# Writing out two steps of ScalarE's loop in a quantised network, with narrower waits for the normalisation factors

## The chip, the cores and the metric

The kernel runs on one core of a Trainium2 chip. The metric is the time on the device in microseconds (us); the median of several runs counts. One execution was recorded by the profiler; its timeline is counted from its first instruction.

## The reference, cut to what matters

The network has two layers on an image batch `x` of 16 x 16 x 16 pixels with 192 channels, 4096 tokens in all: a convolutional mixer, a quantised two-layer network, an attention with relative positions, and a mixture of experts. The change touches the quantised network only:

```python
def _L0_ffn_ref(x0, w1, b1, alpha_w1, alpha_a1, w2, b2, alpha_w2, alpha_a2):
    xq = _quant_act(x0, alpha_a1)            # round(clip(x0 / mean(alpha_a1), -8, 7))
    wq1 = _quant_w(w1, alpha_w1)
    x1 = jnp.einsum('bsd,hd->bsh', xq, wq1)
    x1 = x1 * alpha_w1 * alpha_a1.mean() + b1
    x1 = jax.nn.gelu(x1, approximate=False)
    x1 = jnp.clip(x1, -10.0, 10.0)
    hq = _quant_act(x1, alpha_a2)
    wq2 = _quant_w(w2, alpha_w2)
    x2 = jnp.einsum('bsh,dh->bsd', hq, wq2)
    return x2 * alpha_w2 * alpha_a2.mean() + b2
...
t = t + _L0_ffn_ref(_ln_t(t), ...)           # _ln_t: (v - mean) / sqrt(var + 1e-5) over 192 channels
```

## The kernel before, in words

The tokens lie as 32 tiles of 128, in `CHUNKS` = 8 chunks of `CT` = 4 tiles. The quantised network goes through the chunks in eight steps, and each engine has its own hand-written order of them; semaphores join the orders.

**Factors (GpSimd).** VectorE takes mean and variance of each tile while it adds the convolution's output (L1049 to L1056). GpSimd makes the factors for two chunks at a time in `ffn_norm(k)`: from the moments of chunks 2k and 2k+1 the scale `f_scale` (L661, L663) and the shift `f_move` (L666), and then it counts `f_shift` up by one. Its order is `ffn_norm(0)`, the output bias, the low parts of later weights, `ffn_norm(1)`, `ffn_norm(2)`, `ffn_norm(3)`. So `f_shift` at 2 covers chunks 0 to 3, and at 4 all eight.

**A step of chunk n on ScalarE** (`ffn_step`): `ffn_normalise(n + 1)`, four activations (L1407) that scale and shift the next chunk's tiles into `xqf`; then for the six hidden tiles a GELU out of PSUM (L1424), each when TensorE has filled it (`f_h`), the first of each three also when VectorE has emptied the same buffer of the step before (`f_hl`); after the fourth one activation over the first three tiles that scales and rounds them (L1429, `f_hr`); and last `ffn_transposed(n + 1)` (L1413), the copy of the next chunk's transposed rows out of PSUM. A normalisation has two conditions: `f_shift`, and that VectorE has rounded the chunk before out of `xqf` (`f_round`). Where n is a plain number `ffn_normalise` waits for the count that this chunk reads, `n // 2 + 1`. In a loop n is a register value, and it waits for nothing, so the kernel waits ahead of the loop for all four counts (L1441).

**VectorE's step n** (`ffn_step`): round and clip the next chunk (L965, L972), from the third step on the statistics of the next layer for the chunk that was finished (L1011, L1020), the two limits of the first half of the hidden values (L985 to `hqa`, L991 to `hq`), the scaling of the previous chunk's output (L998, `ys`), rounding of the second half (L978), adding the output to x (L1004), the limits of the second half.

**TensorE's step n** (`ffn_step`): six hidden tiles (L1688) into a ring of four PSUM banks, so that tile m of a step waits for the GELU of four tiles before; the first half of the previous chunk's output (L1699, L1701), the transposes of the next chunk (L1679), the second half of the output. Steps 0 and 7 are written out, steps 1 to 6 are a loop of three passes.

Behind the network, the attention's inputs begin with products at L1753 and relative positions at L1837; VectorE's `hqa` and `hq` of step 7 come just ahead.

Of the kernel before, what the change touches and what calls it, by code (L numbers as in the profile page):

```python
# [28 lines left out]
CHUNKS = TILES // CT  # L29
# [31 lines left out]
def flat(ap):  # L61

    names = [f"a{i}" for i in range(len(ap.shape) - 1)]
    return ap.rearrange(f"p {' '.join(names)} -> p ({' '.join(names)})")
# [48 lines left out]
def past(engine, semaphore, count):  # L113

    if not isinstance(count, int) or count > 0:
        engine.wait_ge(semaphore, count)
# [18 lines left out]
def build(nc, a, out, qk_rows):  # L135
    ctx = ExitStack()
    with ctx:
# [669 lines left out]
        def _(dve):  # L807
# [290 lines left out]
            def inputs(it, following, first=False):  # L1098
# [36 lines left out]
                for j in range(REL_UNIT, UNITS):  # L1135
                    d, m, half = (j - REL_UNIT) // 4, (j - REL_UNIT) // 2 % 2, j % 2
                    dve.wait_ge(i_hi, it * (UNITS - 4) + j - 3)
                    src, dst = rel_views(in_ring[IN_BANK[j]], rel[:, d, 1, m, :], d, half)
                    _, high = rel_views(in_ring[IN_BANK[j]], rel[:, d, 0, m, :], d, half)
                    dve.tensor_tensor(dst, src, high, ALU.subtract).then_inc(i_drained, 1)  # L1140
                    if not following:
                        first_maximum(j)
                    elif j in (REL_UNIT + 3, REL_UNIT + 4):
                        low_parts(n_hi, it * 2 + 4, 1, in_T[1], n_lo, j == REL_UNIT + 3, j == REL_UNIT + 4)
# [171 lines left out]
        def _(act):  # L1316
# [84 lines left out]
            def ffn_normalise(n):  # L1401
                if isinstance(n, int):
                    act.wait_ge(f_shift, n // 2 + 1)
                past(act, f_round, n)
                for t in range(CT):
                    at_t = bass.ds(n * CT + t, 1)
                    last = act.activation(xqf[:, t, :], flat(x[:, at_t, :]), ACT.Identity, scale=f_scale[:, at_t],  # L1407
                                          bias=f_move[:, at_t])
                last.then_inc(f_scaled, 1)

            def ffn_transposed(n, u):
                act.wait_ge(f_tp, n + 1)
                act.activation(flat(xqT[:, u, :, :]), T[u][0:HALF, :].bitcast(BF16), ACT.Copy).then_inc(f_xqT, 1)  # L1413

            def ffn_step(n, u, following):
                if following:
                    ffn_normalise(n + 1)
                else:
                    normalise(0, 0)
                for m in range(HT):  # L1420
                    if m % 3 == 0:
                        past(act, f_hl, 2 * n + m // 3 - 1)
                    act.wait_ge(f_h, n * HT + m + 1)
                    act.activation(hid[:, m, :], bank[(2 * u + m) % 4], ACT.Gelu, bias=b1[:, m:m + 1],  # L1424
                                   scale=s1[:, m:m + 1]).then_inc(f_gelu, 1)
                    if m == 3:

                        act.wait_ge(f_gelu, n * HT + 3)
                        act.activation(flat(hid[:, 0:3, :]), flat(hid[:, 0:3, :]), ACT.Identity, scale=act2[:, 1:2],  # L1429
                                       bias=magic[:, 0:1]).then_inc(f_hr[0], 1)  # L1430
                if following:
                    ffn_transposed(n + 1, 1 - u)
                else:
                    high_parts(n_tp, 1, 0, in_T[0], n_hi)
# [3 lines left out]
            ffn_normalise(0)  # L1438
            ffn_transposed(0, 0)
            ffn_step(0, 0, True)  # L1440
            act.wait_ge(f_shift, 4)  # L1441
            with act.Fori(0, CHUNKS // 2 - 1, 1) as it:
                for u in range(2):
                    ffn_step(it * 2 + u + 1, 1 - u, True)

            def high_parts(ready, n, u, banks, done, first=True, rest=True):

                if first:
                    act.wait_ge(ready, n)
                    act.activation(T1[:, u, :], banks[0], ACT.Copy)  # L1450
                if rest:
                    act.activation(T2[0:REST, u, :], banks[1][0:REST, :], ACT.Copy).then_inc(done, 1)

            def normalise(n, u):
                act.wait_ge(n_shift, n + 1)
                if not (isinstance(n, int) and n < 2):
                    act.wait_ge(n_tp, n - 1)
                for t in range(CT):
                    at_t = bass.ds(n * CT + t, 1)
                    last = act.activation(xn[:, u, t, :], flat(x[:, at_t, :]), ACT.Identity, scale=ln_rstd[:, at_t],  # L1460
                                          bias=ln_shift[:, at_t])
                last.then_inc(n_norm, 1)
# [122 lines left out]
        def _(pe):  # L1585
# [186 lines left out]
            def maximum(b, third, o, h):  # L1772

                for batch, (_, _, first, _) in enumerate(BATCHES):
                    if h == first:
                        pe.wait_ge(operands[batch][o], (third + 1) * BATCH)
                if not (isinstance(b, int) and b == 0 and h < 2):
                    pe.wait_ge(m_drained, b * HEADS + h - 1 if h else b * HEADS - 1)
                for qt in range(2):
                    last = pe.matmul(m_ring[h % 2][:, qt * PX:(qt + 1) * PX], qa[0:QROWS, o, h, qt * P:(qt + 1) * P],  # L1780
                                     ka[0:QROWS, o, h, :], start=True, stop=True)
                last.then_inc(m_filled, 1)
# [333 lines left out]
```

## Time and profile before

| what | value |
|---|---|
| three runs, median (lowest to highest) | 732.42 us (731.65 to 736.4) |
| profiled execution, as timed | 730.8 us |
| its span, first to last instruction | 729.0 us |
| mean granted TensorE clock | 0.978 of full speed |
| busy: TensorE, VectorE, ScalarE, GpSimd | 676.8, 507.6, 450.0, 314.8 us |

Engines are named PE (TensorE's matmuls), PEld (its weight loads), DVE (VectorE), ACT (ScalarE), POOL (GpSimd) and SP (SyncE). L1407 is line 1407 of the kernel. An arrow in a row reads "written from": `xqf<-x,f_move,f_scale`. A row's bracket gives the idle time ahead of it and what ended that. A clock of 1.00 is 2.4 GHz, of 0.50 is 1.2 GHz.

### The profile page before, as it was taken

Reading aid. Unit: us, or ns where it says so; the run is one execution under the profiler, and the core shown is the slowest. Engines: PE = TensorE matmul, PEld = TensorE weight load, DVE = VectorE, ACT = ScalarE, POOL = GpSimd, SP = SyncE. Lnnn points to the kernel's source line nnn. Section 1 sums busy time; section 2 is a strip of 40 time slices with the busy share of each in tenths; the row PEclk is TensorE's granted clock in tenths of the full one; section 3 lists DMA queues with packets and bytes.
Section 4 is the critical chain, followed back from the end, with each engine's and each line's share of the span. In section 5 each row is a group of like instructions: output and inputs, shape, how many; then the busy total and the mean of one; then the engine's idle time right before and its main releaser. Section 6 shows DMA issues by size and latency. Waiting matters only on the chain.

```text
span 729.0 us, 17428 instructions
## 1 busy us (share of the span) xinstructions
PE 676.8 (93%) x6083; PEld 440.9 (60%) x6083; DVE 507.6 (70%) x1254; ACT 450.0 (62%) x812; POOL 314.8 (43%) x420
## 2 busy tenths in 40 slices
PE   7998686698987999999999999999999999999997
PEld 4877354466676566666666556565555665666654
DVE  5888799988888788888888554555555555556443
ACT  5765799956763767677777754545454544454442
POOL 6528326663776334444331033433334343434332
PEclk9989799999999999999999999999999999999999
DMA  8600000026578444444442000000000000000000
GB/s 236 147 1 1 0 1 0 0 49 204 174 223 249 135 129 126 135 121 112 116 115 56 5 1 1 23 1 23 1 22 0 22 0 22 0 5 16 0 24 22
DMA packets 58250, 45.92 MB, mean 63 GB/s; under 512 B 6415, under 2 KB 50255, under 8 KB 58195
## 3 DMA queue, kind: packets, MB, share of 16 engines
q1 hardware_dynamic: 56380, 40.99, 19.7%
q0 software_dynamic: 1824, 4.33, 2.1%
q8 instruction: 27, 0.44, 0.2%
q14 instruction: 19, 0.16, 0.1%
HBM read 28.40 MB, written 15.73 MB: 61 GB/s over the span
## 4 chain that ended last, share of the span: by engine, by line
PE 62%; DVE 18%; issue 6%; ACT 6%; DMA 4%; POOL 2%; SPq 1%; DVEq 1%; ACTq 0%; POOLq 0%
PE S L1962 12%; PE Z L1994 9%; PE S L1994 7%; PE Z L1877 4%; PE T L1780 4%; DMA qa<-negm 4%; PE S L1753 3%; PE S L1865 3%; DVE mx L1077 2%; PE Z L1753 2%; PE S L1650 2%; PE S L1999 2%; PE S L1837 2%; PE S L1888 1%; POOL turned L718 1%
## 5 line engine op out<-in xcount | busy, mean ns | idle before, releaser
L794 POOL TENSOR_TENSOR hl<-hf,hh 128x512 f16<-128x512 f32 x96 | 111.0, 1157 | 197.7 <-ACT hh L1564 197.7
L1077 DVE TENSOR_REDUCE mx<-T 128x2 f32<-128x512 f32 x192 | 124.9, 688 | 23.7 <-PE T L1780 23.1
L1564 ACT ACTIVATE hh<-hf 128x512 f16<-128x512 f32 x96 | 60.5, 630 | 81.5 <-DVE hf L1280 81.5
L1962 PE MATMUL S<-wdown,hh 128*128 128x192 f16 x744 | 86.9, 246 | 0.0
L1527 ACT ACTIVATE prob<-S 128x512 f32<-128x512 f32 x128 | 72.4, 592 | 22.6 <-PE S L1865 21.3
L1994 PE MATMUL S<-T,wgu 128*128 128x512 f16 x336 | 79.4, 379 | 0.2
L1994 PE MATMUL Z<-T,wgu 128*128 128x512 f16 x336 | 79.6, 379 | 0.0
L1780 PE MATMUL T<-ka,qa 112*128 112x256 f16 x384 | 74.5, 275 | 2.9 <-DVE mx L1077 1.5
L1280 DVE TENSOR_TENSOR hf<-Z,sg 128x512 f32<-128x512 f32 x48 | 33.0, 687 | 53.2 <-ACT sg L1560 52.9
L1962 PEld LDWEIGHTS S<-wdown,hh 128*128 128x128 f16 x744 | 63.1, 98 | 8.4 <-issue 5.9
L1280 DVE TENSOR_TENSOR hf<-S,sg 128x512 f32<-128x512 f32 x48 | 33.1, 690 | 50.2 <-ACT sg L1560 50.2
L1560 ACT ACTIVATE sg<-Z 128x512 f32<-128x512 f32 x48 | 28.4, 592 | 52.0 <-PE Z L1994 44.9
L1865 PE MATMUL S<-qa,ka 124*128 124x256 f16 x256 | 49.6, 277 | 6.4 <-DMA qa<-negm 6.4
L1994 PEld LDWEIGHTS S<-T,wgu 128*128 128x128 f16 x336 | 32.0, 98 | 38.1 <-DVE hf L1280 3.4
L1994 PEld LDWEIGHTS Z<-T,wgu 128*128 128x128 f16 x336 | 30.4, 97 | 38.7 <-issue 8.9
L1271 DVE SCALAR_TENSOR_TENSOR x<-S,comb,x 128x192 f32 (+1 forms) x92 | 34.2, 413 | 26.5 <-PE S L1962 26.3
L1877 PE MATMUL Z<-prob,Vb 128*17 128x256 f32 x768 | 50.8, 382 | 0.3 <-ACT negm L1468 0.2
L1962 PE MATMUL S<-wdown,hl 128*128 128x192 f16 x372 | 51.0, 246 | 0.0
L1780 PEld LDWEIGHTS T<-ka,qa 112*128 112x128 f16 x384 | 34.9, 98 | 15.0 <-DVE mx L1077 6.1
L1688 PE MATMUL S<-xqT,wq 96*128 96x512 bf16 x96 | 27.2, 408 | 14.8 <-ACT xqT L1413 8.0
L1560 ACT ACTIVATE sg<-S 128x512 f32<-128x512 f32 x48 | 28.5, 594 | 19.9 <-PE S L2000 14.0
L1527 ACT ACTIVATE prob<-Z 128x512 f32<-128x512 f32 x64 | 37.8, 590 | 2.4 <-PE Z L1865 2.0
(287 smaller groups left out, 1442.6 us busy)
## 6 DMA issues: line engine op xcount, KB each, us to landing
qk_rows<-qk SPq DMA_DIRECT2D x12, 512.0 KB, 5.0
qk_rows<-rel SPq DMA_DIRECT2D x8, 512.0 KB, 3.7
qa<-qk_rows SPq DMA_DIRECT2D x32, 128.0 KB, 2.8
qa<-qk_rows SPq DMA_DIRECT2D x16, 256.0 KB, 3.5
x<-in_x SPq DMA_DIRECT2D x8, 384.0 KB, 5.5
out<-x SPq DMA_DIRECT2D x7, 384.0 KB, 2.6
qk_rows<-rel SPq DMA_DIRECT2D x8, 256.0 KB, 4.5
qa<-qk_rows SPq DMA_DIRECT2D x32, 64.0 KB, 2.7
```

The costliest lines, as they stand in the source:

```text
L794: gp.tensor_tensor(hl[:, e % 2, m, :], hf[:, m, :], hh[:, e % 2, m, :], ALU.subtract).then_inc(h_lo, 1)
L1077: dve.tensor_reduce(mx[:, o, :, h], m_ring[h % 2].rearrange("p (t k) -> p t k", t=2), AX.X, ALU.max).then_inc(m_drained, 1)
L1280: dve.tensor_tensor(hf[:, m, :], g_ring[j % 2][1], sg[:, j % 2, :], ALU.mult).then_inc(g_drained, 1)
L1527: act.activation(prob[:, i, :], s_ring[i % 3], ACT.Exp, scale=HD ** -0.5).then_inc(s_drained, 1)
L1560: act.activation(sg[:, j % 2, :], g_ring[j % 2][0], ACT.Silu).then_inc(g_silu, 1)
L1564: act.activation(hh[:, e % 2, m, :], hf[:, m, :], ACT.Copy).then_inc(h_hi, 1)
L1753: last = pe.matmul(dst, lhsT, rhs, start=(n == 0), stop=(n == len(parts) - 1))
L1780: last = pe.matmul(m_ring[h % 2][:, qt * PX:(qt + 1) * PX], qa[0:QROWS, o, h, qt * P:(qt + 1) * P], ka[0:QROWS, o, h, :], start=True, stop ...
L1865: last = pe.matmul(s_ring[h % 3][:, kt * PX:(kt + 1) * PX], ka[0:SROWS, o, h, kt * P:(kt + 1) * P], qa[0:SROWS, o, h, :], start=True, stop ...
L1877: last = pe.matmul(z_bank[h % 4 * 2 * HD:h % 4 * 2 * HD + HD + 1, 0:PX], Vb[:, o, kt, h, :], prob[:, h, kt * PX:(kt + 1) * PX], start=(kt ...
L1962: last = pe.matmul(d_bank[half][:, t * C:(t + 1) * C], h[:, e % 2, m, tok], wdown[:, w, e, m, :], start=(k == m == 0), stop=(k == 2 and m ...
L1994: last = pe.matmul(g_ring[j % 2][k], wgu[:, w, cols], t[:, u, :], start=(fresh and i == 0), stop=(not fresh and i == 3))
```

## The change

ScalarE's steps 1 and 2 are written out ahead of its loop with plain numbers for n. Each thereby waits inside `ffn_normalise` for the count it reads, which for chunks 2 and 3 is two. The wait for four counts stands behind them, ahead of the loop, which now runs two passes (steps 3 to 6) instead of three. Nothing of any other engine's order is changed.

```diff
             ffn_normalise(0)
             ffn_transposed(0, 0)
             ffn_step(0, 0, True)
+            for n in (1, 2):
+                ffn_step(n, n % 2, True)
             act.wait_ge(f_shift, 4)
-            with act.Fori(0, CHUNKS // 2 - 1, 1) as it:
+            with act.Fori(1, CHUNKS // 2 - 1, 1) as it:
                 for u in range(2):
                     ffn_step(it * 2 + u + 1, 1 - u, True)
```

## Rows read from the trace of the kernel before

**Rows 1.** The page's busy times, whole span (us, share, instructions).
```profile
PE 676.8 (93%) x6083; PEld 440.9 (60%) x6083; DVE 507.6 (70%) x1254; ACT 450.0 (62%) x812; POOL 314.8 (43%) x420
```

**Rows 2.** Windows around the network: length, busy us per engine, clock, DMA share.
```profile
79.52:86.02 6.50, 3.92 (x16) 1.47 (x16) 5.61 (x13) 2.19 (x4) 4.22 (x5) 0.70 0.00 0
86.02:146.12 60.10, 42.24 (x328) 26.42 (x329) 52.67 (x127) 59.86 (x90) 27.95 (x36) 0.95 0.00 1
```

**Rows 3.** Waits from 60 to 130: us in total, times, longest us.
```profile
ACT xqf L1407 <- POOL f_move L666: 4.3, 1, 4.3
...
DVE hqa L985 <- ACT hid L1429: 3.3, 1, 3.3
...
DVE xqb L965 <- ACT xqf L1407: 2.6, 1, 2.6
```

**Rows 4.** The chain that ended last, from 55 to 126: start, us, what.
```profile
85.41 0.21 POOL f_move L666
...
92.20 1.03 DVE hqa L985
```

**Rows 5.** Timeline of ScalarE: start, us, instruction, count, idle before.
```profile
80.70 1.01 ACT L1413 ACTIVATE xqT<-T 96x1024 bf16<-96x1024 bf16 x1
86.02 1.86 ACT L1407 ACTIVATE xqf<-x,f_move,f_scale 128x192 f32 x4 [4.30 <-POOL f_move L666]
87.78 2.76 ACT L1424 ACTIVATE hid<-S,b,s 128x512 f32<-128x512 f32 x4
90.43 1.66 ACT L1429 ACTIVATE hid<-hid,magic,act 128x1536 f32<-128x1536 f32 x1
...
93.32 1.02 ACT L1413 ACTIVATE xqT<-T 96x1024 bf16<-96x1024 bf16 x1
94.22 1.87 ACT L1407 ACTIVATE xqf<-x,f_move,f_scale 128x192 f32 x4
```

**Rows 6.** Timeline of GpSimd: the second and the fourth f_move.
```profile
72.53 0.20 POOL L666 TENSOR_TENSOR f_move<-f_tmp,f_scale 128x8 f32<-128x8 f32 x1
...
85.41 0.20 POOL L666 TENSOR_TENSOR f_move<-f_tmp,f_scale 128x8 f32<-128x8 f32 x1
```

**Rows 7.** Timeline of VectorE around steps 0 and 1.
```profile
78.20 0.36 DVE L972 TENSOR_SCALAR xq<-xqb 128x768 bf16<-128x768 bf16 x1
...
83.60 1.02 DVE L985 TENSOR_SCALAR hqa<-hid,qlim 128x1536 bf16<-128x1536 f32 x1
84.65 0.62 DVE L991 TENSOR_SCALAR hq<-hqa,qlim 128x1536 bf16<-128x1536 bf16 x1
...
92.20 1.02 DVE L985 TENSOR_SCALAR hqa<-hid,qlim 128x1536 bf16<-128x1536 f32 x1 [3.27 <-ACT hid L1429]
...
93.79 1.02 DVE L998 TENSOR_TENSOR ys<-Z,s 128x384 f32<-128x384 f32 x2
```

**Rows 8.** Timeline of TensorE in step 1.
```profile
81.77 3.27 PE L1688 MATMUL S<-xqT,wq 96*128 96x512 bf16 x8 [1.58 <-ACT xqT L1413]
88.60 1.89 PE L1688 MATMUL S<-xqT,wq 96*128 96x512 bf16 x4 [3.55 <-ACT hid L1424]
90.28 0.37 PE L1699 MATMUL Z<-b_rows,bias_ones 128*128 128x192 bf16 x1
...
92.45 0.61 PE L1679 MATMUL T<-identb,xq 128*96 128x128 bf16 x8
92.90 0.25 PE L1699 MATMUL Z<-b_rows,bias_ones 128*128 128x192 bf16 x1
```

**Rows 9.** VectorE's groups by line, 92.0 to 141.9: busy us, mean ns | idle before.
```profile
L985 DVE TENSOR_SCALAR hqa<-hid,qlim 128x1536 bf16<-128x1536 f32 x12 | 12.1, 1008 | 3.3 <-ACT hid L1429 3.3
...
L1018 DVE MEMSET carry<- 128x1 f32 x6 | 0.4, 59 | 0.7 <-DVE bnst L1011 0.7
```

**Rows 10.** Windows of TensorE's clock, columns as in rows 2.
```profile
78.70:82.10 3.40, 1.12 (x11) 0.71 (x11) 3.30 (x12) 3.01 (x4) 0.95 (x2) 1.00 0.00 0
82.10:92.37 10.27, 6.72 (x26) 3.27 (x24) 4.19 (x7) 6.35 (x10) 3.27 (x4) 0.50 0.00 0
92.37:95.80 3.43, 3.17 (x32) 2.26 (x30) 3.40 (x6) 3.43 (x7) 0.00 (x0) 1.00 0.00 0
```

**Rows 11.** Timeline of TensorE in the attention's inputs: a stop without a releaser.
```profile
171.10 0.66 PE L1837 MATMUL S<-turned,wrel 128*128 128x64 f16 x17 [2.08 <-issue]
```

## The prediction

> **What bounds the kernel now.** The place of the change decides what it can be worth, so I read the stage before the engines' totals. TensorE is busy for 676.8 us of the span [rows 1], which suggests that only TensorE's work counts. The stage table says otherwise for the stage touched: from 86.02 to 146.12 us ScalarE is busy for 59.86 of 60.10 us and VectorE for 52.67, while TensorE has 42.24 [rows 2]. The quantised network runs on ScalarE and VectorE, and TensorE waits for both. In the 6.50 us just ahead of that stage ScalarE has only 2.19 us of work [rows 2]. That is the hole to look at.
>
> The list of waits names it: ScalarE's normalisation waits once, for 4.3 us, for GpSimd's f_move at L666, and VectorE then waits 2.6 us for ScalarE's normalised rows and 3.3 us for its rounded hidden values [rows 3]. The chain that ended last runs exactly there: GpSimd's last f_move at 85.41, and then VectorE's hqa at 92.20 [rows 4]. ScalarE's timeline shows the hole: its copy of the transposed chunk 1 starts at 80.70 and lasts 1.01, and its next instruction starts at 86.02 [rows 5]. What that instruction reads, the scale and shift of chunk 2, was written by the f_move at 72.53; the one at 85.41 makes those of chunks 6 and 7 [rows 6]. The wait is for four counts of f_shift where two are read.
>
> **The change part by part.**
>
> *Removed: the wait for the fourth count ahead of step 1.* The new waits, for two counts, were satisfied at 72.53 + 0.20 = 72.73 [rows 6]. Chunk 2 also waits until VectorE has rounded chunk 1, which comes ahead of the clip at 78.20 [rows 7]. So the four normalisations can follow the copy directly. In steady state they start 94.22 - 93.32 = 0.90 after it [rows 5], which puts them at 80.70 + 0.90 = 81.60 instead of 86.02: ScalarE starts step 1 by **4.42 us** earlier.
>
> *What is late next, step by step.* Every event of step 1 on ScalarE is shifted by 4.42 unless another engine holds it.
> - The hidden tiles: TensorE starts chunk 1's tiles at 81.77 and does four in 3.27 us, at half clock, some 0.82 each [rows 8]. The first GELU is due at 87.78 - 4.42 = 83.36 [rows 5]; its tile is there at 82.6, and each later GELU (0.69 or less) meets a tile that is ready or a few tenths short. The fourth is due near 85.4, with its tile at 85.04.
> - The fourth GELU also overwrites what VectorE must have taken from step 0: the hqa that starts at 83.60 and takes 1.02 [rows 7], done at 84.62. That holds nothing.
> - VectorE ends step 0 at 84.65 + 0.62 = 85.27 [rows 7] and takes its rounding and clip of chunk 2 then, as their input is ready at 83.5. Next it needs ScalarE's rounded hidden values of step 1: these start at 90.43 - 4.42 = 86.01 and take 1.66, so VectorE's hqa moves from 92.20 to 92.20 - 4.42 = 87.78 [rows 5, 7]. That is the link the chain uses [rows 4].
> - From 92.20 on VectorE has no hole: over 92.0 to 141.9 its hqa line has 3.3 us idle ahead of it, all of it the wait that ends at 92.20, and no line has more than 0.7 besides [rows 9]. So a VectorE that starts 4.42 earlier ends the stage 4.42 earlier, given that ScalarE feeds it at the same distance, which it does, as it is full too [rows 2].
>
> *Kept, and now free: the wait for four counts, moved ahead of step 3.* ScalarE reaches it after two more steps of 94.22 - 86.02 = 8.20 us each, near 81.60 + 16.4 = 98.0, and the count is there at 85.61 [rows 5, 6]. It costs nothing; its cover is 12 us. Only GpSimd being over 12 us later would undo that.
>
> *Added: two steps written out instead of passes of the loop.* The same 24 activations, with constant addresses. No instruction of another engine moves past another, no DMA is issued by the part touched, and what ScalarE has behind the waits is the same as before. The index arithmetic of the first pass disappears; it lies beside 59.86 us of work in 60.10 [rows 2], so I take nothing for it (bound from above: all 0.24 of idleness in that stage).
>
> *TensorE's clock.* Between 82.10 and 92.37 it ran at half clock, having worked 1.12 of the 3.40 us before [rows 10]. Where ScalarE is earlier, TensorE's work must fit between. From 85.04 it has two hidden tiles and the first half of chunk 0's output, 92.45 - 88.60 = 3.85 us at half clock [rows 8], so at worst they end at 88.89, then eight transposes of chunk 2 (92.90 - 92.45 = 0.45 at full clock, 0.9 at half) [rows 8], to 89.8; ScalarE wants these at 93.32 - 4.42 = 88.90. Then follows the second output half, 92.45 - 90.28 = 2.17 at half clock [rows 8], to 91.96, and VectorE wants it at 93.79 + 0.47 - 4.42 = 89.84 [rows 7]. So if the clock stays down throughout, VectorE loses 91.96 - 89.84 = 2.1 us; if it returns in the course of the hidden tiles, nothing. In the trace it came back with TensorE running without a break from 88.60; in the changed kernel the break between 85.04 and 88.60 is gone, so it can return earlier. I take the end at nothing, which is the nearer.
>
> *Sum.* 4.42 us gained, bounds 2.3 (clock down throughout) to 4.7 (with the 0.24), less 0 for all the rest. After 146.12 no engine works by a fixed time: the DMA share is 0.00 from 79.52 to 146.12 [rows 2], so no transfer is in flight that would refuse to move, and all that follows is released by this stage. Against the profiled execution (span 729.0 us, 730.8 as timed) that is 726.4. The median of the runs shown, 732.42, is 1.6 above that execution, so I forecast 732.42 - 4.42 = **728.0 us**, 0.6% less.
>
> A measurement of this kernel can tell about 1%, some 7.3 us, from no change; the forecast lies inside that.
>
> **The rivals.**
>
> *A: TensorE at half clock takes the wait over.* Worked out above: ScalarE waits for the transposes and VectorE for the second output half, and 2.1 of 4.42 is given back: 732.42 - 2.3 = 730.1. For it: the half-clock stretch of 10.27 us [rows 10]. Against it: TensorE now has unbroken work where it had a break.
>
> *B: the gain is swallowed, or the change doesn't do what it says.* Either something not seen holds step 1 (ScalarE would still stand until 85.6), or the later stages give the time back: 732.4. For it: the attention stages wait on transfers, and a stage's start often shifts within such waits. Against it: each other condition of the normalisation is dated above and lies before 81.6 [rows 5 to 7], and no transfer is under way.
>
> *C: slower, by ScalarE's loops.* The written-out steps make ScalarE's code longer, and the code of its four later loops lies elsewhere than before. If a jump back then had to wait for its code, the price is that of the one such stop which the trace shows: TensorE stood 2.08 us for no releaser at 171.10 [rows 11]. ScalarE's loops jump back 1, 1, 3 and 2 times after the change; with all seven on the path, 14.6 us is lost, and 732.42 + 14.6 - 4.42 = 742.6. It decides from the third on (3 x 2.08 = 6.2 against 4.42). Against it: three passes of the loop touched lie in a stretch where ScalarE is idle for 0.24 us in all [rows 2]. The Trainium skill (Runtime: NRT & Kernel Launch, Instruction fetch mechanics) has the rule behind this: a taken branch to code outside the window of pages on hand must fetch it first. No stop of that kind stands on ScalarE in this trace.
>
> **How the numbers follow.** Forecast 0.68, A 0.16, B 0.12, C 0.04. The range: at the top it takes in A (730.1) and most of the way to B, to 731.5; at the bottom the forecast, less the 0.24, less what the clock can vary elsewhere. The runs of before lie between 731.65 and 736.4, and I allow 1.7 us below the forecast: 726.0. What is left out is half of B, C and the tail of the forecast. Faster by over 1% (under 725.1) would need 2.9 us beyond the sum: 0.04, the forecast's tail. Slower by over 1% (over 739.7) needs six of C's stops on the path, 6 x 2.08 - 4.42 = 8.1: 0.02, and 0.01 for a disturbed measurement. Within 1%: 0.93.
>
> **What would show it right or wrong.** Right: no wait of ScalarE for f_move; its first normalisation of chunk 2 at 81.6 and VectorE's hqa at 87.8; no hole on VectorE after that; the stage's end, the first product of the attention inputs (146.12 now), at 141.7. A shows as a wait of VectorE's ys for TensorE near 90; B as ScalarE waiting at 81.7 for another releaser, or as an attention stage longer by 4 us; C as idle stretches of ScalarE at its jumps, ended by no releaser. A ScalarE start at 81.6 with the stage ending later than 144 would prove the sum wrong.

## The result, and the profile after

The changed kernel takes 725.5 us (median of 16 runs, 723.01 to 729.94), the kernel before 731.46 beside it (16 runs, 727.64 to 736.4). The ratio is 0.9915, with a 95% interval from 0.9895 to 0.9936: **6.2 us less, between 4.7 and 7.7**, or 0.85%. I had forecast 4.42 us less, 728.0, within 726.0 to 731.5. The gain has the direction that I had forecast, but it is larger, and the median lies 0.5 below the range. Of the 2.5 us between 728.0 and 725.5, 1.0 is the base: I started from 732.42, the median of three runs, and sixteen give 731.46. The other 1.5 is gain that the sum does not hold. Medians leave out runs that lie more than 1.5% above the fastest of their kernel; there are such runs only of the kernels cut short, further below.

The profiled execution of the changed kernel took 728.35 us and has a span of 726.6, only 2.4 below before's 729.0. That one execution lies above its kernel's median, and before's 730.8 below its own. So the profile is read here for where things moved, and the medians for how much.

The list of waits, from 60 to 130 us; the columns are the engine, what waits, its releaser, the sum of us, the count and the longest:

```profile
ACT xqT L1413 <- PE T L1681: 6.2, 2, 5.9
...
DVE hqa L985 <- ACT hid L1429: 1.7, 1, 1.7
```

The first line is ScalarE's copies waiting for TensorE's transposes; its 5.9 belongs to chunk 0, and was 6.4 before. ScalarE's wait for f_move (4.3) and VectorE's wait for the normalised rows (2.6) are gone, and VectorE's wait for the rounded hidden values shrank from 3.3 to 1.7 [rows 3]. ScalarE's timeline shows why, with GpSimd's two `f_move` below it:

```profile
79.97 1.01 ACT L1413 ACTIVATE xqT<-T 96x1024 bf16<-96x1024 bf16 x1
80.88 1.86 ACT L1407 ACTIVATE xqf<-x,f_move,f_scale 128x192 f32<-128x192 f32 x4
82.63 2.88 ACT L1424 ACTIVATE hid<-S,b,s 128x512 f32<-128x512 f32 x4
85.41 1.65 ACT L1429 ACTIVATE hid<-hid,magic,act 128x1536 f32<-128x1536 f32 x1
...
88.68 1.02 ACT L1413 ACTIVATE xqT<-T 96x1024 bf16<-96x1024 bf16 x1 [0.28 <-PE T L1681]
```

```profile
71.81 0.20 POOL L666 TENSOR_TENSOR f_move<-f_tmp,f_scale 128x8 f32<-128x8 f32 x1
...
84.68 0.40 POOL L666 TENSOR_TENSOR f_move<-f_tmp,f_scale 128x8 f32<-128x8 f32 x1
```

The normalisation of chunk 2 follows the copy of chunk 1 after 0.91, where before it stood until 86.02 [rows 5]. It no longer cares for the `f_move` at 84.68. In this execution everything up to that copy came 0.73 earlier than in before's (79.97 against 80.70), a difference of the convolution ahead of it that the change has no part in. So each time below has 0.73 added before it is laid beside the prediction.

VectorE's timeline, and its groups over 87.0 to 137.2 (the last column is the idle time ahead of them):

```profile
87.17 1.02 DVE L985 TENSOR_SCALAR hqa<-hid,qlim 128x1536 bf16<-128x1536 f32 x1 [1.68 <-ACT hid L1429]
88.22 0.62 DVE L991 TENSOR_SCALAR hq<-hqa,qlim 128x1536 bf16<-128x1536 bf16 x1
88.76 0.55 DVE L998 TENSOR_TENSOR ys<-Z,s 128x384 f32<-128x384 f32 x1
89.83 0.56 DVE L998 TENSOR_TENSOR ys<-Z,s 128x384 f32<-128x384 f32 x1 [0.53 <-PE Z L1703]
```

```profile
L985 DVE TENSOR_SCALAR hqa<-hid,qlim 128x1536 bf16<-128x1536 f32 x12 | 12.1, 1008 | 1.7 <-ACT hid L1429 1.7
...
L998 DVE TENSOR_TENSOR ys<-Z,s 128x384 f32<-128x384 f32 x12 | 6.2, 550 | 0.5 <-PE Z L1703 0.5
```

The link of the chain that stood at 92.20 [rows 4] stands at 87.17, or 87.90 after the 0.73. One small hole is new: `ys` waits 0.53 for the second half of TensorE's output. The windows say why (length of the window; then busy us of PE, PEld, DVE, ACT, POOL; then the granted clock):

```profile
77.70:81.00 3.30, 1.06 (x10) 0.50 (x8) 3.23 (x12) 3.30 (x5) 0.58 (x1) 0.98 0.00 0
81.00:87.60 6.60, 6.56 (x22) 3.18 (x23) 4.70 (x8) 6.60 (x10) 3.84 (x5) 0.50 0.00 0
87.60:91.00 3.40, 3.35 (x35) 2.56 (x33) 2.84 (x5) 3.12 (x7) 0.00 (x0) 0.99 0.00 0
```

TensorE is granted half clock (1.2 GHz) for 6.60 us, after 3.30 us in which it worked 1.06, and is busy for 6.56 of them. Before, the half-clock stretch was 10.27 us long and held the break that ScalarE's stop made [rows 8, 10]. That the hole comes from the clock is read from these rows and not tested by a run of its own; it is also not in every execution, as the profiles below show. TensorE's timeline shows the break gone, and the first product of the attention's inputs at the end:

```profile
81.04 5.30 PE L1690 MATMUL S<-xqT,wq 96*128 96x512 bf16 x12 [1.58 <-ACT xqT L1413]
86.13 0.37 PE L1701 MATMUL Z<-b_rows,bias_ones 128*128 128x192 bf16 x1
...
88.03 0.61 PE L1681 MATMUL T<-identb,xq 128*96 128x128 bf16 x8
...
141.71 5.08 PE L1755 MATMUL S<-T,wqkv 128*128 128x512 f16 x15 [2.47 <-DVE T L1091]
```

The six hidden tiles of step 1 follow each other from 81.04 on, the output's first half at once behind them, and the transposes of chunk 2 run back at full speed. The first product moved from 146.12 to 141.71 [rows 2], or to 142.44 after the 0.73: 3.68 us in this pair of profiles.

### The profile page after: what moved, and what is told of

Read it like the earlier page. It is cut to its first block, busy times and chain, and to the rows that moved or that the text cites. A ratio compares the mean times of both kernels' runs of the same rounds, so it can differ in the third digit from the quotient of the medians.

```text
span 726.6 us, 17399 instructions
## 1 busy us (share of the span) xinstructions
PE 678.0 (93%) x6083; PEld 441.6 (61%) x6083; DVE 507.6 (70%) x1254; ACT 450.2 (62%) x812; POOL 315.5 (43%) x420
## 4 chain that ended last, share of the span: by engine, by line
PE 62%; DVE 14%; ACT 7%; issue 6%; DMA 5%; POOL 3%; SPq 1%; DVEq 1%; POOLq 0%; ACTq 0%
PE S L1964 12%; PE Z L1996 9%; PE S L1996 7%; PE Z L1879 4%; PE T L1782 4%; DMA qa<-negm 4%; PE S L1755 3%; PE S L1867 3%; POOL turned L718 2%; DVE mx L1077 2%; PE Z L1755 2%; PE S L1652 2%; PE S L2001 2%; PE S L1839 2%; PE S L1890 1%
## 5 line engine op out<-in xcount | busy, mean ns | idle before, releaser
L742 POOL TENSOR_TENSOR carry_g<-negone 128x1 f32<-128x1 f32 x16 | 3.0, 186 | 85.0 <-PE Z L1879 84.9
```

## The experiments

All ratios are against the kernel before, run on the same chip beside the experiment.

### Which of the two edits is it?

**The steps written out, the old wait kept.** The edit, against the changed kernel:

```diff
+            act.wait_ge(f_shift, 4)
             for n in (1, 2):
                 ffn_step(n, n % 2, True)
-            act.wait_ge(f_shift, 4)
```

> The changed kernel with the wait for four counts put back ahead of the two written-out steps, so that only the writing out is left of the change. Theory W (the gain is the wait's alone, one microsecond at the end for each microsecond that ScalarE no longer waits): the time of the kernel before, 731.5 us within 0.8. Rival U (the writing out itself saves what the prediction missed, 6.1 measured less 4.4 predicted): about 1.6 faster than before, 729.9. Rival C (TensorE's clock, held down by the stop, costs the rest): as W, 731.5, with the stop and the long half-clock stretch still there.

Measured: 731.18 us, ratio 0.9986 [0.9961, 1.0012]. ScalarE's wait and VectorE's timeline in its profile:

```profile
ACT xqf L1407 <- POOL f_move L666: 3.7, 1, 3.7
...
DVE ys L998 <- PE Z L1703: 0.9, 1, 0.9
```

```profile
95.43 1.02 DVE L985 TENSOR_SCALAR hqa<-hid,qlim 128x1536 bf16<-128x1536 f32 x1 [3.26 <-ACT hid L1429]
```

The stop is back, VectorE waits 3.26 us for the rounded hidden values as before [rows 3], and the time is that of the kernel before. VectorE's `ys` has its hole of 0.9 here too, so that hole is nothing that the changed wait brought. By the times alone the writing-out may still be worth something: the interval goes from 2.9 us less to 0.9 more and holds the 1.6 of U. The profile speaks against it: from the copy of chunk 1 to the first product of the attention's inputs this kernel takes 66.20 us, the kernel before 65.42.

**The loop kept, the wait alone changed.** Against the kernel before:

```diff
-            act.wait_ge(f_shift, 4)
+            act.wait_ge(f_shift, 2)
             with act.Fori(0, CHUNKS // 2 - 1, 1) as it:
                 for u in range(2):
                     ffn_step(it * 2 + u + 1, 1 - u, True)
+                act.wait_ge(f_shift, 4)
```

> The kernel before with its loop of three passes kept, a wait for two counts ahead of it and the wait for four at the end of each pass, so that only the narrower wait is left of the change. W and C: the time of the changed kernel, 725.5 us within 0.8. U: 1.6 above it, 727.1.

Measured: 725.98 us, ratio 0.9912 [0.988, 0.9945], the same as the changed kernel, and no wait for f_move. VectorE:

```profile
91.47 1.02 DVE L985 TENSOR_SCALAR hqa<-hid,qlim 128x1536 bf16<-128x1536 f32 x1 [1.58 <-ACT hid L1429]
...
93.06 1.02 DVE L998 TENSOR_TENSOR ys<-Z,s 128x384 f32<-128x384 f32 x2
```

Within these intervals the wait is the whole gain. In the profiles the loop costs nothing either: from the copy of chunk 1 to the first product it is 61.01 us here and 61.74 in the changed kernel. The profiled execution reached the copy of chunk 1 only at 84.38, so its 91.47 is to be read from there: `hqa` starts 7.09 after that copy, against 7.20 in the changed kernel (87.17 - 79.97) and 11.50 before (92.20 - 80.70) [rows 5, 7]. Here `ys` has no hole.

### Does the end move with the stop, one for one?

**The kernel before, its last factors later by GpSimd's idle products.** Three products on buffers that are free then stand ahead of the last factors; their results are not used:

```diff
                 gp.wait_ge(f_mv, 2 * k + 2)
+                if k == 3:
+                    gp.wait_ge(qkv_ready, 2)
+                    gp.wait_ge(wq_ready, 1)
+                    for scratch in (stage, w1s, w2s):
+                        gp.tensor_tensor(scratch[:, :, :], scratch[:, :, :], scratch[:, :, :], ALU.mult)
```

> The kernel before with three extra products on GpSimd (rows of weights that nobody reads any more) ahead of the factors of chunks 6 and 7, some 8 to 9 us, so that ScalarE's wait for the fourth count grows from 4.3 to about 12 to 13 us. W: the end moves by what the wait grows, one for one: 731.5 + 8.5 = 740.0. If a microsecond of this wait is worth more than one at the end, as 6.1 measured for 4.4 predicted would have it (1.4 for one): 731.5 + 11.8 = 743.3. U: one for one as well.

Measured: 739.31 us, ratio 1.0102 [1.006, 1.0145], or 7.5 us more. The stop grew by 7.7 us, from 4.3 [rows 3] to

```profile
ACT xqf L1412 <- POOL f_move L671: 12.0, 1, 12.0
```

So a longer stop reaches the end about in full, within an interval of 4.4 to 10.6 us.

**Shorter stops.** The kernel with the loop kept and the new wait gets a second wait ahead of its loop, for one of GpSimd's earlier steps on the last factors: `act.wait_ge(f_steps, 11)` (the scale's input is there) or `act.wait_ge(f_steps, 10)` (one step earlier).

> The loop kept as in the kernel before, with the narrower wait, and ahead of it a wait for the second of GpSimd's three steps towards the last factors: ScalarE stands some 3.1 us instead of 4.4 or none. W, one for one: 725.8 + 3.1 = 728.9. If the stop costs more than its length because of the clock (6.5 for 4.4): 725.8 + 4.6 = 730.4.

> As the one before, waiting only for the first of the three steps: ScalarE stands some 0.5 us. W: 726.3. C: the same within 0.5, as TensorE then has no longer break and its clock is that of the changed kernel, half-clock time some 29 us.

Measured: 732.44 us, ratio 1.0011 [0.9984, 1.0039], and 729.26, 0.9961 [0.9927, 0.9994]. Their stops were

```profile
ACT xqf L1407 <- POOL f_tmp L661: 3.4, 1, 3.4
```

```profile
ACT xqf L1407 <- POOL f_tmp L659: 1.0, 1, 1.0
```

Both came out slower than I had written. Counted from 6.3 us below before, where the changed kernel and the one with the loop kept lie, stops of 1.0, 3.4, 4.3 and 12.0 us cost 3.4, 7.1, 6.3 and 13.8 us, each uncertain by some 2.5. By these figures having a stop costs about two us beyond its length, and that part does not grow with it. But the figure hangs on the base: counted from 5.4 us, the mean gain of the four kernels without the stop that are named at the end, it is one to two us, and the uncertainty is as large. The profiles do not show such a surcharge in the network: from the copy of chunk 1 to the first product the two short stops take 62.1 and 64.7 us, where the kernels without the stop take 61.2 on average, so the network pays 0.9 and 3.5 us for stops of 1.0 and 3.4.

### Is the cover of the moved wait real?

**The changed kernel with the same idle products.**

> The changed kernel with the three extra products on GpSimd ahead of the factors of chunks 6 and 7, which made them 7.7 us later in the kernel before and cost it 7 us. The prediction says that the moved wait for four counts has a cover of 12 us: no wait of ScalarE for f_move, and the time of the changed kernel, 725.8 us within 0.8. If the cover were smaller than the delay, up to 7 us slower.

Measured: 731.75 us, ratio 1.0003 [0.9977, 1.003]: slower than the changed kernel by 6, though ScalarE never waits for f_move. VectorE's and GpSimd's timelines show another cause:

```profile
83.15 2.34 DVE L996 TENSOR_SCALAR hq<-hqa,qlim 128x1536 bf16<-128x1536 bf16 x1
85.42 3.50 DVE L983 TENSOR_SCALAR hid<-hid,act 128x1536 f32<-128x1536 f32 x1
88.95 2.74 DVE L990 TENSOR_SCALAR hqa<-hid,qlim 128x1536 bf16<-128x1536 f32 x1
```

```profile
82.29 2.79 POOL L662 TENSOR_TENSOR stage<-stage 128x1152 f32<-128x1152 f32 x1 [2.93 <-DVE f_mvs L1061]
85.04 3.06 POOL L662 TENSOR_TENSOR w1s<-w1s 96x1536 f32<-96x1536 f32 x1
88.06 2.82 POOL L662 TENSOR_TENSOR w2s<-w2s 128x1152 f32<-128x1152 f32 x1
```

VectorE's `hq`, `hid` and `hqa` take 0.62, 1.01 and 1.01 elsewhere; beside the products they take 2.34, 3.50 and 2.74. My probe hurt VectorE. In the kernel before, the same products made the same instructions as long (2.34, 3.50 and 2.74), but VectorE was through with them before ScalarE's stop ended, so they cost nothing there. Here they are on the path: from the copy of chunk 1 to the first product it is 67.83 us instead of 61.2. So this was no test of the cover, and I made another.

**The changed kernel, its last factors late with no work added.** One wait on GpSimd, until VectorE is done with the first half of step 1's hidden values:

```diff
             ffn_norm(2)
+            gp.wait_ge(f_hl, 3)
             ffn_norm(3)
```

> The changed kernel with GpSimd's last factors held back by a wait for VectorE's third limit step (some 88.8 us), without extra work on GpSimd: the last f_move ends near 93 instead of 85, still ahead of ScalarE's third step at some 97.8. The prediction's cover of 12 us: the time of the changed kernel, 725.8 within 0.8. If the cover is less: ScalarE waits for f_move and the time rises.

Measured: 726.01 us, ratio 0.9943 [0.9916, 0.9971]. The last factors are now made 7.7 us later, and nobody waits for them:

```profile
92.37 0.85 POOL L666 TENSOR_TENSOR f_move<-f_tmp,f_scale 128x8 f32<-128x8 f32 x1
```

The cover holds. This profile also reached the copy of chunk 1 at the very time of before's (80.71 against 80.70), so it is the one to lay beside before's without an offset. ScalarE, then VectorE, then TensorE at the start of the attention's inputs and of its scores:

```profile
80.71 1.01 ACT L1414 ACTIVATE xqT<-T 96x1024 bf16<-96x1024 bf16 x1
81.61 1.86 ACT L1408 ACTIVATE xqf<-x,f_move,f_scale 128x192 f32<-128x192 f32 x4
83.37 0.77 ACT L1425 ACTIVATE hid<-S,b,s 128x512 f32<-128x512 f32 x1
```

```profile
87.79 1.02 DVE L986 TENSOR_SCALAR hqa<-hid,qlim 128x1536 bf16<-128x1536 f32 x1 [1.57 <-ACT hid L1430]
...
89.43 1.01 DVE L999 TENSOR_TENSOR ys<-Z,s 128x384 f32<-128x384 f32 x2
```

```profile
141.94 3.40 PE L1756 MATMUL S<-T,wqkv 128*128 128x512 f16 x15 [2.46 <-DVE T L1092]
...
229.90 0.58 PE L1868 MATMUL S<-qa,ka 124*128 124x256 f16 x2 [3.36 <-DMA qa<-negm]
```

The first product moved from 146.12 to 141.94, by 4.18. Its fifteen matmuls take 3.40, at full clock, where before's profile had them at 5.08, for the most part at half. The span is 723.3 against 729.0: 5.7 less, 4.18 of it earned in the network and the rest behind it.

### Where does the part beyond the stop's length come from?

**The changed kernel, TensorE kept busy through step 0's end.** Eleven idle matmuls around the transposes of chunk 1, into the unused half of a bank:

```diff
                 else:
+                    pe.wait_ge(c_res, B - 2)
+                    fill(3)
                     next_transposes()
+                    fill(8)
```

> The changed kernel with eleven extra matmuls of TensorE in the two idle stretches around the transposes of chunk 1, into a PSUM bank that is free then; they add work whose result is overwritten. If they keep TensorE at full clock in step 1: W: the two small holes that the profile of the changed kernel still shows there go (0.53 us on VectorE, 0.28 on ScalarE), and the time falls by 0.5 to 0.7 us, to 724.9. C: the clock is worth the missing 1.6 us or more, so a further 1.5 is to be had, 724.0 or less. If the clock falls all the same: no difference.

Measured: 728.27 us, ratio 0.9934 [0.9905, 0.9964]. Its profile shows VectorE's holes gone, and the step from `hqa` to `hqa` at 8.45 us instead of 9.07, but it is no faster than the changed kernel. Nor is the hole a property of the changed kernel: the profiles of the loop kept and of the factors late have none and the times are the same. So the 0.53 is not where the time beyond the forecast lies.

**The kernel before, TensorE kept busy through the stop.** TensorE's steps 1 and 2 are written out, with six idle matmuls ahead of the fifth hidden tile of step 1:

```diff
                 for m in range(first, HT):
+                    if isinstance(n, int) and n == 1 and m == 4:
+                        fill(6)
                     hidden(n, u, m)
```

> The kernel before, with TensorE's steps 1 and 2 written out and six extra matmuls in step 1 ahead of the fifth hidden tile, where TensorE stands for 3.5 us because ScalarE stands (they go to a bank that is overwritten later). ScalarE's wait stays. Theory W (only ScalarE's wait counts): the time of the kernel before, 732 us within 0.8. Theory C (the stop also leaves TensorE at half clock afterwards, and that lengthens VectorE's next step): the step of VectorE after the stop, 8.46 to 9.67 us in the profiles of kernels with the stop so far, is 8.45, TensorE's half-clock time falls from some 39 us to 30, and the time falls by about 1, to 731.

Measured: 732.52 us, ratio 0.9995 [0.9963, 1.0026]. VectorE's step after the stop is 8.52 us, and TensorE's half-clock time from the copy of chunk 1 to the first product is 6.8 us instead of 10.2; over the whole execution it is 42 us, not the 30 expected. No time came back, so I find no sign that half clock within the stop is the missing part; but TensorE's code moved with this edit too.

**Idle matmuls ahead of the attention.** Eight ahead of the first products of its inputs and twelve ahead of its first scores, in the kernel before and in the changed one; then the first eight alone in the changed one:

```diff
             pe.wait_ge(f_gelu, CHUNKS * HT)
+            for _ in range(8):
+                pe.matmul(bank[1], wqkv[:, 0, 0:P], wqkv[:, 0, 0:512], start=True, stop=True)
             inputs(0, True, True)
...
             pe.wait_ge(i_drained, UNITS * (B // QB) - 2)
+            for _ in range(12):
+                pe.matmul(bank[4], wqkv[:, 0, 0:P], wqkv[:, 0, 0:512], start=True, stop=True)
             step(0, 0, 0, False, 2)
```

> The kernel before with extra matmuls of TensorE (results overwritten) in the two places where the attention begins and TensorE stands: eight ahead of the first product of its inputs, twelve ahead of the first scores. Theory P (the gain above 4.4 lies in the attention's start, where the half-clock stretches, 3.4 to 6.8 us in the profiles, fall otherwise once the network ends 4.4 us earlier): with these places filled the clock stays up in both kernels, this one falls by about 2 us, to 730, and the changed kernel with the same fills is 4.4 below this one. Theory W (the wait alone, and 6.5 instead of 4.4 is a matter of which executions were met): no less than before by the fills except by chance, and the difference to the changed kernel with fills is 4.4 all the same. Theory C (the cost lies in the network's own steps after the stop): the difference stays at 6.5.

> The changed kernel with the same two fills. P: 4.4 below the kernel before with fills, so about 725.6, as the changed kernel alone. C: 6.5 below it, so about 724 or as the changed kernel. In its profile no half-clock stretch at the first products of the attention's inputs and none at the first scores.

> The changed kernel with the first of the two fills alone, ahead of the attention's inputs. P: half of the effect of both fills on the attention's start; the stage from the first normalised row of step 1 to the first scores, 86.0 to 90.3 us from its first activation in the profiles so far, is at the lower end.

Measured: 728.44 us, ratio 0.9959 [0.9934, 0.9983]; 723.69, 0.9888 [0.9858, 0.9917]; 724.68, 0.9908 [0.9883, 0.9933]. In the kernel before, the fills alone gain 3.0 us [1.2, 4.8], without touching the stop. Its first scores start 0.45 behind them, at full clock, where the kernel with the factors late, above, had 0.58 for the same two:

```profile
235.79 2.75 PE L1947 MATMUL Z<-wqkv 128*128 128x512 f16 x12
238.99 0.39 PE L1867 MATMUL S<-qa,ka 124*128 124x256 f16 x2 [0.45 <-DMA qa<-negm]
```

Between the two filled kernels the difference is 4.75 us, but with 12 and 6 runs it is uncertain by some 2.5 us, so it does not tell P (4.4) from C (6.5). The changed kernel with both fills has the lowest median of all, but its interval overlaps that of the changed kernel, so it is not shown to be better; the same holds for the first fill alone. In the profiles of these two the first products do run at full clock, but half-clock stretches of 6.8 and 3.4 us come later in the inputs, from 165 us on, so in these two executions the clock fell later instead.

**Kernels cut short.** Four end behind the network and two behind the attention's inputs; what follows is left out, and x is stored as the output.

> The kernel before, cut off behind the quantised network: attention and mixture of experts are left out, x is written out as the network leaves it. The difference to the changed kernel cut at the same place is what the network itself gains. Theory N (all of the 5.9 us that the whole kernels differ by arises in the network): 5.9 us. Theory A (the wait gives 4.2 to 4.4 and the steps after it 0.5, the rest arises in the attention): 4.7 to 4.9.

> The changed kernel cut off at the same place. N: 5.9 us below the other. A: 4.7 to 4.9 below it.

> The kernel with the two steps written out and the wait for four counts kept ahead of them, cut off behind the quantised network (attention and mixture of experts are left out, x is written out as the network leaves it). Theory A (the wait gives 4.2 to 4.4, the clock after the stop about 0.5 in the network's steps, the rest arises in the attention): the time of the kernel before cut there, 169.0 us. Medians count, since single executions of the kernel before cut there lie 4 us above the others because of a longer convolution.

> The kernel with the loop of three passes and the narrower wait, cut off at the same place. A: the time of the changed kernel cut there, 164.0 us, so 4.7 to 5.0 below the other. N (all of the 5.9 us arises in the network): 5.9 below it.

> The kernel before, cut off behind the attention's inputs: the scores, the values and the mixture of experts are left out. A: the difference to the changed kernel cut there is larger than behind the network, 5.5 to 5.9 us. N: the same as behind the network.

> The changed kernel cut off behind the attention's inputs. A: 5.5 to 5.9 us below the kernel before cut there. N: as behind the network.

| cut | with the stop | without | difference |
|---|---|---|---|
| network: kernel before, changed kernel | 168.48 | 163.99 | 4.5 |
| network: written out with the old wait, loop with the new | 167.73 | 165.22 | 2.5 |
| through the inputs: kernel before, changed kernel | 256.10 | 249.24 | 6.9 |

These are medians of 3 to 5 runs each; over all 5 or 6 the differences are 5.0, 3.2 and 6.1. Both network pairs together give 3.6 us, uncertain from 2.5 to 5.4, and the pair through the inputs 6.9, from 3.5 to 8.9. These intervals overlap, so the cuts do not show that the inputs add to the gain.

**The profiles cut at the same places.** Every profile of a kernel with attention can be divided without another run, and counted from the copy of chunk 1 the stretches are free of the convolution ahead of it. Lowest to highest, with the mean in brackets, in us:

| stretch | with the stop | without it |
|---|---|---|
| start to the copy of chunk 1 | 80.6 to 84.5 | 80.0 to 84.4 |
| copy of chunk 1 to the first product | 65.42 to 66.31 (65.82), 5 profiles with the whole stop | 60.91 to 61.74 (61.16), 7 profiles |
| of this at half clock | 6.8 to 13.7 (10.9) | 0.2 to 6.8 (4.4) |
| first product to the experts' first | 266.4 to 270.4 (268.5), 6 profiles with a stop of any length | 265.1 to 270.3 (267.1), 5 profiles |
| of this at half clock | 3.4 to 10.2 (8.0) | 3.4 to 10.2 (6.1) |
| the experts to the end | 314.5 | 314.5 |

(The kernels with fills ahead of the attention are left out of the stretch that they touch, and the changed kernel with GpSimd's products out of the network.) The network's gain is clear of the scatter: 4.66 us, 0.2 more than the 4.42 priced and 0.4 more than the stop in these five profiles, 4.3 on average. The attention's is not. Its length goes with its own half-clock time, whether the stop stands or not: 265.1 to 266.4 us where that is 3.4, 266.9 to 268.4 where it is 6.7 or 6.8, and 268.1 to 270.4 where it is 10.2.

## Why the prediction was right, and where it was wrong

- **What bounds the stage, and the stop.** Right. Taking the stop away, and nothing else, gives the whole gain within its interval; making it 7.7 us longer costs 7.5 [4.4, 10.6].
- **The dates.** Laid beside the profile with the same start: normalisation 81.60 forecast, 81.61 seen; the first GELU 83.36 and 83.37; `hqa` 87.78 and 87.79; the first product 141.7 and 141.94. In the changed kernel's own profile (0.73 added) they are 81.61, 83.36, 87.90 and 142.44, the last one late by VectorE's hole and a little more.
- **The moved wait at nothing.** Right: late by another 7.7 us, the last factors still hold nobody.
- **The writing-out at nothing.** Right as far as the profiles go; the interval of 0.9961 to 1.0012 leaves room for up to 2.9 us.
- **Rival A** (TensorE at half clock takes the wait over) happens in small: 0.28 us on ScalarE and 0.53 on VectorE in one profile, of the 2.1 that I had priced, and no such hole of VectorE in two others. **Rival B** is out: on the median the later stages gave nothing back. **Rival C** is out: no stop of ScalarE without a releaser appeared.
- **What failed: the base, and the term "all that follows is released by this stage", that is, by the same amount.** The base, 732.42, was the median of three runs; beside the changed kernel sixteen runs give 731.46. That part of the miss has nothing to do with the mechanism. For the gain I priced the stop at its length and bounded it at 4.7 with ScalarE's 0.24 of idleness. I allowed TensorE's clock only as a loss, taken as nothing; a gain by it had no term, and only 2.0 us of room below, of which the base used 1.0. The measured gain is 6.2 us, with an interval from 4.7 to 7.7, that is 0.3 to 3.3 more than 4.42. The other kernels without the stop gained 6.4 (loop kept), 4.8 (step 0 filled) and 4.2 us (factors late), by their ratios of 731.46, so the excess is nearer to one us than to three.

Where the excess comes from is **in part shown, and for the rest open**. Some 0.2 to 0.4 us of it lies in the network, by the table of stretches. There VectorE's step after the stop is longer with it, by some 0.4 us on average over the profiles (8.45 to 9.67 with the stop; 8.45 to 8.49 without, but for the changed kernel's 9.07, and leaving out the kernel in which GpSimd's products hold VectorE), and in the long ones `ys` waits for TensorE at half clock.

The rest could lie in TensorE's clock behind the network. That this clock is worth something there is shown: idle matmuls just ahead of those stages gain 3.0 us in the kernel before. That the stop lowers it there is not shown. The mean granted clock of the executions was 0.974 in the kernel before and in that with the old wait, 0.971 and 0.976 with the shorter stops, 0.969 with the long one, and 0.979 to 0.981 in the four kernels without the stop (means over 6 to 16 executions each, over 113 for the kernel before). But most of this is the network itself: 6.5 us less at half clock there, as in the table, are 0.0045 of the mean over 729 us. As an estimate, 0.006 of the mean is some 8 us at half clock, which leaves about 2 for the attention, and at the 1.4 and 2.4 us by which the mean length of the attention (265.9, 267.3, 269.8) rises from 3.4 to 6.8 and to 10.2 us at half clock, that would be about one us. It would fit, but the profiles with and without the stop overlap, and the 6.5 is itself uncertain by about 3.

Among the 125 executions of the kernel before and of that with the old wait, the longer ones are those with the lower clock (correlation -0.88). That does not point at the attention either: the profiles that reach the copy of chunk 1 late, at 84.1 to 84.5, had 20.5 to 23.9 us at half clock ahead of it, the others, at 79.7 to 81.8, had 13.7 to 20.5, and the change has no part in that.

## What to carry to other kernels

A wait ahead of a loop for all that the loop will ever need is worth reading against what its first pass reads: the stop shows in the list of waits, and dating each later condition, one by one, gave the shift of the next instructions to about a tenth of a us. Then take the end's gain as about the stop's length where the engines behind it are full, leave room on both sides for TensorE's clock in the stages that follow, and take the base from many runs: here three runs lay 1.0 us above sixteen. One profiled execution gives the places; here its span moved by 2.4 us where the median moved by 6.2, so sizes want many runs.

## What the runs showed of the hardware that I had not expected

**GpSimd's large products hold VectorE.** In the kernel with idle products on GpSimd, shown above, VectorE's limits and roundings, normally 0.62 to 1.01 us, took 2.34 to 3.50 us, and the three ended 0.4 to 0.8 us behind the three products (at 85.49, 88.92 and 91.69, the products at 85.08, 88.10 and 90.88). The Trainium skill (SBUF — State Buffer, "🔬 SBUF: two separate sides") says that the pair of ports which the two engines share is an exclusive lock that the first comer, GpSimd or a VectorE instruction that needs the pair, keeps for its whole instruction. The trace agrees: each of the three began beside a product and ended 0.41, 0.82 and 0.81 us behind it, where its usual length is 0.62, 1.01 and 1.01, which is what it would look like if it did its work once the product was over.

**TensorE stands for no releaser inside a run of equal matmuls.** In the changed kernel as before [rows 11]:

```profile
166.88 0.66 PE L1839 MATMUL S<-turned,wrel 128*128 128x64 f16 x17 [2.27 <-issue]
```

Of the profiles of whole kernels all but one have such a stop, of 1.6 to 3.0 us, and always at the same instruction, counted from the start of TensorE's program: 17 matmuls of the run are left where nothing was added ahead of it, and in the kernel with eight idle matmuls ahead of the inputs it stands eight matmuls earlier, with 25 left:

```profile
174.32 0.89 PE L1837 MATMUL S<-turned,wrel 128*128 128x64 f16 x25 [2.99 <-issue]
```

With eleven added it stands eleven earlier (28 left, 1.69 us). In the kernel with TensorE's steps 1 and 2 written out, which moves far more instructions ahead of it, no stop of that kind appears. So the stop belongs to a place in TensorE's program and not to what the matmul waits for.

The traces also show what arrives there. One DMA queue of the profile, q8, is of the kind "instruction", and its packets are 16384 bytes each, 27 in an execution of the kernel before. In all fifteen profiles with the stop (13 of whole kernels, 2 cut behind the inputs) one such packet begins between 0.9 us ahead of the stop's start and 0.6 us behind it and takes 1.0 us, and TensorE goes on 1.29 to 1.52 us behind its end. In the kernel before it runs from 168.79 to 169.80, and TensorE goes on at 171.10; the kernel's own transfers fill the DMA engines meanwhile (401 GB/s from 168.5 to 171.2). In the kernel without the stop the packet ends at 172.66, and a matmul that had stood for 0.45 us starts at 174.10, 1.44 behind it. So by its timing the stop is most likely a wait for the next stretch of TensorE's code. It stays an inference: which packet holds whose code the profile does not name, and the other packets come without such a stop of TensorE.

It was not tried whether the two us can be gained by moving the place to where TensorE idles anyway; the kernel in which the stop is absent (732.52 us) took no less time.
